# Quantised cross-attention: transposing the softmax weights by DMA inside SBUF, with score pieces of 1536 keys and value loads on GpSimd's queue

## The diff under test

- The TensorE transposes, their PSUM tensor, their identity and the copies out of PSUM on VectorE and ScalarE are gone. SyncE issues one transposing DMA per piece, `qa_r` (112 x 1536 fp16, SBUF) to `qa_rT` (12 blocks of 128 x 112, SBUF): 8 per query tile, 64 in all.
- Scores, scaling, exponentials and products all go in pieces of 1536 keys. `qa_t` has nine buffers, `qa_r` three and `qa_rT` four, each of one piece. The products of a piece are put three pieces behind the scores of the tile after it.
- The loads of the values move from SyncE's to GpSimd's queue; load n+2 is issued once part n is scaled. The loads of the other keys and their scales stay on SyncE's queue, between the transposes of tile 2; `L2_wp`, `L2_bp` and the context load come before those of tile 1, the weights `L2` before those of tile 7.
- The last step of a tile's output on VectorE comes a tile later, and VectorE waits for the products itself.

```diff
-UNIT, PIECE, KROW = 1024, 2048, 128
+UNIT, KROW = 1536, 128
...
-TSLOTS, RSLOTS, TTSLOTS = NP + 1, 3, 3
+TSLOTS, RSLOTS, TTSLOTS = NU + 1, 3, 4
+LAG = 3
...
         @block.sync
+            def turn(m):
+                i, u = divmod(m, NU)
+                sp.wait_ge(sem["qa_exped"], m + 1)
+                if m >= TTSLOTS:
+                    sp.wait_ge(sem["qa_pv"], m - TTSLOTS + 1)
+                n = len(chunks(u))
+                sp.dma_start_transpose(rT[:, m % TTSLOTS, 0:n, :], r[:, m % RSLOTS, 0:n * KROW])\
+                  .then_inc(turned[m % TTSLOTS], 16)
...
+            for i in range(NTILE):
+                if i == 1:
+                    sp.dma_start(core.wp[:, :, :], dram["L2_wp"]).then_inc(signal(core, "pj_loaded").sem, 16)
+                    sp.dma_start(core.bp[:, :], dram["L2_bp"]).then_inc(signal(core, "pj_loaded").sem, 16)
+                    load_ahead(core, sp)
+                if i == NTILE - 1:
+                    sp.wait_ge(sem["qa_v_ready"], HALVES * NVP)
+                    load_weights(core, sp, "L2")
+                for u in range(NU):
+                    if i == TILES - 2:
+                        other_half(u)
+                    turn(i * NU + u)
...
         @block.gpsimd
+            def load(n):
+                half, k = divmod(n, NVP)
+                if n >= 2:
+                    pool.wait_ge(sem["qa_v_ready"], n - 1)
...
+                pool.dma_start(vst[:, n % 2, 0:c1 - c0, :], src).then_inc(v_loaded[n % 2], 16)
...
+            load(0)
+            load(1)
...
+                if n + 2 < HALVES * NVP:
+                    load(n + 2)
...
         @block.tensor
-            def turn(i, u):
...
-                    last = pe.transpose(pt[0:rows(c), n % 2, j * TR:(j + 1) * TR], r[:, piece % RSLOTS, at:at + rows(c)],
-                                        ident_h[0:TR, 0:TR])
...
-            def products(i, u):
-                n = i * NU + u
-                pe.wait_ge(sem[("qa_even_out", "qa_odd_out")[n % 2]], n // 2 + 1)
+            def products(m):
+                i, u = divmod(m, NU)
+                pe.wait_ge(turned[m % TTSLOTS], 16 * (m // TTSLOTS + 1))
...
+            total = NTILE * NU
+            for s in range(total + NU + LAG):
+                if s + 1 < total:
+                    scores(s + 1)
+                if s >= NU + LAG:
+                    products(s - NU - LAG)
+                if s >= 2 * NU and s % NU == 4:
+                    spread_sums(s // NU - 2)
...
         @block.vector
-            def turned_out(i, u):
...
         @block.scalar
-                if piece >= RSLOTS:
-                    act.wait_ge(sem["qa_turned"], (piece - RSLOTS) // NP * NU + ((piece - RSLOTS) % NP + 1) * 2)
...
+                if m >= RSLOTS:
+                    k = m - RSLOTS
+                    act.wait_ge(turned[k % TTSLOTS], 16 * (k // TTSLOTS + 1))
```

More of the change, by code:

```diff
@@ L1070, in tensor @@
             turn(q - 2, 1)
-UNIT, PIECE, KROW = 1024, 2048, 128
-NU, NP, NKC = -(-KEYS // UNIT), -(-KEYS // PIECE), -(-KEYS // KROW)
+UNIT, KROW = 1536, 128
+NU, NKC = -(-KEYS // UNIT), -(-KEYS // KROW)
 UCH = UNIT // KROW
-TSLOTS, RSLOTS, TTSLOTS = NP + 1, 3, 3
-OUT_ON_VECTOR = {1: (0,), 2: (1,), 4: (3,), 6: (5,), 8: (7,), 11: (11,)}
-OUT_ON_SCALAR = {2: (2,), 3: (4,), 4: (6,), 5: (8, 9, 10)}
+TSLOTS, RSLOTS, TTSLOTS = NU + 1, 3, 4
+LAG = 3
 VPART = 12
@@ L1090, in stage_quantised_attention @@
     nc, dram = core.nc, core.dram
-    names = ("qa_scored", "qa_maxed", "qa_top", "qa_bias", "qa_exped", "qa_turned", "qa_even_out", "qa_odd_out", "qa_pv",
-             "qa_v_ready", "qa_summed", "qa_inverted", "qa_dz", "qa_zb", "qa_zb_out", "qa_own", "qa_own_sum", "qa_out", "qa_vcol", "qa_vcol_out", "qa_rows")
+    names = ("qa_scored", "qa_maxed", "qa_top", "qa_bias", "qa_exped", "qa_pv", "qa_v_ready", "qa_summed", "qa_inverted", "qa_dz",
+             "qa_zb", "qa_zb_out", "qa_own", "qa_own_sum", "qa_out", "qa_vcol", "qa_vcol_out", "qa_rows")
     sem = {n: nc.alloc_semaphore(name=n) for n in names}
@@ L1095, in stage_quantised_attention @@
     other_loaded = [nc.alloc_semaphore(name=f"qa_other_loaded{j}") for j in range(4)]
+    turned = [nc.alloc_semaphore(name=f"qa_turned{j}") for j in range(TTSLOTS)]
     width = lambda u: min(UNIT, KEYS - u * UNIT)
@@ L1100, in stage_quantised_attention @@
         sb = lambda n, s, d: st.enter_context(nc.sbuf_tensor("qa_" + n, s, d))
-        t = sb("t", [TR, TSLOTS, PIECE], F32)
-        r = sb("r", [TR, RSLOTS, PIECE], FP16)
-        rT = sb("rT", [KROW, TTSLOTS, UCH * TR], FP16)
+        t = sb("t", [TR, TSLOTS, UNIT], F32)
+        r = sb("r", [TR, RSLOTS, UNIT], FP16)
+        rT = sb("rT", [KROW, TTSLOTS, UCH, TR], FP16)
         vst = core.values_place.rearrange("p (a c d) -> p a c d", a=2, d=128)
@@ L1109, in stage_quantised_attention @@
         top, bias = sb("top", [TR, 2], F32), sb("bias", [TR, 2], F32)
-        z = sb("z", [TR, 2, NP], F32)
+        z = sb("z", [TR, 2, NU], F32)
         rz, over = sb("rz", [TR, 1], F32), sb("over", [TR, 1], F32)
@@ L1115, in stage_quantised_attention @@
         out, out_q = sb("out", [128, QT, HH], F32), sb("out_q", [128, QT], F32)
-        ident_h = sb("ident_h", [128, 128], FP16)
         ps = st.enter_context(nc.psum_tensor("qa_ps", [TR, 2, UNIT], F32))
-        pt = st.enter_context(nc.psum_tensor("qa_pt", [KROW, 2, 1024], FP16))
         pv = st.enter_context(nc.psum_tensor("qa_pv_ps", [128, 2, 512], F32))
@@ L1123, in _, with other_half @@
         def _(sp):
[L1124 to L1143, removed]
+            def turn(m):
[6 more added lines that the diff above has]
+                  .then_inc(turned[m % TTSLOTS], 16)
+            def other_half(u):
                 sp.wait_ge(sem["qa_maxed"], (TILES - 1) * NU + u + 1)
@@ L1150, in _ @@
                 sp.dma_start(core.key_scale[0:TR, at], spread(dram["scales"][HH:H2, at], 0, QT)).then_inc(other_loaded[u % 4], 16)
[L1151 to L1154, removed]
+            sp.dma_start(same_head[:, :], dram["same_head"]).then_inc(sem["qa_rows"], 16)
+            for i in range(NTILE):
[10 more added lines that the diff above has]
+                    turn(i * NU + u)
         @block.gpsimd
         def _(pool):
+            def load(n):
+                half, k = divmod(n, NVP)
+                if n >= 2:
+                    pool.wait_ge(sem["qa_v_ready"], n - 1)
+                dims = slice(half * 128, (half + 1) * 128)
+                c0, c1 = k * VPART, min((k + 1) * VPART, KEYS // KROW)
+                src = dram["v"][c0 * KROW:c1 * KROW, dims].rearrange("(c p) d -> p c d", p=KROW)
+                pool.dma_start(vst[:, n % 2, 0:c1 - c0, :], src).then_inc(v_loaded[n % 2], 16)
+                if k == NVP - 1:
+                    pool.dma_start(vst[0:rows(NKC - 1), n % 2, c1 - c0, :], dram["v"][c1 * KROW:KEYS, dims])\
+                        .then_inc(v_loaded[n % 2], 16)
+            load(0)
+            load(1)
             for n in range(HALVES * NVP):
@@ L1172, in _, with scores @@
                 last.then_inc(sem["qa_v_ready"], 1)
+                if n + 2 < HALVES * NVP:
+                    load(n + 2)
         @block.tensor
         def _(pe):
-            def scores(i, u):
-                n = i * NU + u
-                if n >= 2:
-                    pe.wait_ge(sem["qa_maxed"], n - 1)
+            def scores(m):
+                i, u = divmod(m, NU)
+                if m >= 2:
+                    pe.wait_ge(sem["qa_maxed"], m - 1)
                 if i >= TILES:
@@ L1183, in scores @@
                 for at in range(0, width(u), 512):
-                    m = min(512, width(u) - at)
-                    last = pe.matmul(ps[:, n % 2, at:at + m],
+                    n = min(512, width(u) - at)
+                    last = pe.matmul(ps[:, m % 2, at:at + n],
                                      core.q_block[:, half, q0:q0 + QT, :].rearrange("p q h -> p (q h)"),
-                                     core.key_int[:, u * UNIT + at:u * UNIT + at + m], start=True, stop=True)
+                                     core.key_int[:, u * UNIT + at:u * UNIT + at + n], start=True, stop=True)
                 last.then_inc(sem["qa_scored"], 1)
-            def turn(i, u):
[L1191 to L1196, removed]
-                    last = pe.transpose(pt[0:rows(c), n % 2, j * TR:(j + 1) * TR], r[:, piece % RSLOTS, at:at + rows(c)],
-                                        ident_h[0:TR, 0:TR])
-                last.then_inc(sem["qa_turned"], 1)
-            def products(i, u):
-                n = i * NU + u
-                pe.wait_ge(sem[("qa_even_out", "qa_odd_out")[n % 2]], n // 2 + 1)
+            def products(m):
+                i, u = divmod(m, NU)
+                pe.wait_ge(turned[m % TTSLOTS], 16 * (m // TTSLOTS + 1))
                 if i % TILES == 0:
@@ L1210, in products @@
                 for j, c in enumerate(chunks(u)):
```

(53 more changed lines are left out.)

## What the kernel has to compute

```python
q = (x @ Wq + bq).reshape(1, B * N, H, hd)
kv = (cond @ Wkv + bkv).reshape(1, -1, 2, H, hd)
k, v = (kv[:, :, 0], kv[:, :, 1])
...
q = _fq_sym(q, axis=-1)      # rounded to steps of max/127
k = _fq_sym(k, axis=-1)
v = _fq_sym(v, axis=2)
attn = jnp.einsum('bhqd,bhkd->bhqk', q, k)
attn = jax.nn.softmax(attn.astype(jnp.float32), axis=-1)
attn = _fq_unsigned(attn, axis=-1)   # rounded to steps of max/255
out = jnp.einsum('bhqk,bhkd->bhqd', attn, v)
return out @ Wp + bp
```

## Where the time went without the edit

| | before |
|---|---|
| time, median of 3 runs | 679.79 us |
| profiled execution, slowest core (core 1) | span 679.3 us |
| granted TensorE clock, mean | 0.899 of full speed |
| busy in the span: PE, DVE, ACT, POOL | 555.2, 488.9, 279.4, 191.4 us |
| first score matmul to last exponential piece | 297.6 to about 486 us |
| PE scores, transposes, products (L1185, L1197, L1211) | 70.4, 59.2, 57.3 us |
| DVE scaling, DVE copies (L1262, L1283) | 112.4, 28.3 us |
| ACT exponentials, ACT copies (L1362, L1370) | 98.2, 37.9 us |
| POOL scaling of values (L1168) | 53.3 us |
| moved by DMA, over the whole span | 87.78 MB, mean 129 GB/s |

### Its profile

The page is one execution under the profiler, slowest core; times in us unless marked ns, Lnnn a source line. Parts: engine busy times, 40 slices in busy tenths (PEclk is TensorE's granted clock), DMA queues, the critical chain, the costliest instruction groups (busy, mean ns, idle before and its releaser), DMA issues. The chain is left out here.

```text
span 679.3 us, 9768 instructions; the slowest of 8 cores (664.8 to 679.3 us)
## 1 busy us (share of the span) xinstructions
PE 555.2 (82%) x3489; PEld 367.5 (54%) x3489; DVE 488.9 (72%) x967; ACT 279.4 (41%) x450; POOL 191.4 (28%) x106
## 2 busy tenths in 40 slices
PE   3896779999998898548778877598779975999888
PEld 2364536545565665413656555476757623788524
DVE  3689957996489999858779959398558555786042
ACT  1223222322221322204679958489636474343021
POOL 0424323422234565207610207500023243000000
PEclk9899879999999999855789969699769996799879
DMA  8955224978344666444645996400050102940000
GB/s 233 285 169 159 78 65 116 268 231 277 89 110 135 171 192 192 117 119 117 182 132 126 229 240 162 141 17 2 2 196 2 62 1 63 302 181 1 0 1 3
DMA packets 66231, 87.78 MB, mean 129 GB/s; under 512 B 5580, under 2 KB 54027, under 8 KB 65928
## 3 DMA queue, kind: packets, MB, share of 16 engines
q1 hardware_dynamic: 66184, 87.17, 44.3%
HBM read 70.96 MB, written 16.19 MB: 128 GB/s over the span
## 5 line engine op out<-in xcount | busy, mean ns | idle before, releaser
L1042 PE MATMUL kv_ps<-kv_wp,kv_cp 128*125 128x512 f32 x576 | 156.7, 414 | 20.1 <-DVE kv_cp L892 11.4
L1262 DVE CUSTOM_DVE_ANT_0 qa_t<-qa_ps,key_scale 112x1024 f32<-112x1024 f32 x96 | 112.4, 1191 | 29.8 <-PE qa_ps L1185 29.7
L1042 PEld LDWEIGHTS kv_ps<-kv_wp,kv_cp 128*125 128x125 f32 x576 | 103.7, 191 | 55.1 <-DVE kv_kv L905 17.8
L1362 ACT ACTIVATE qa_r<-qa_t,qa_bias,q_scale 112x2048 f16<-112x2048 f32 (+1 forms) x48 | 98.2, 2046 | 19.1 <-DVE qa_bias L1273 18.8
L960 POOL TENSOR_TENSOR kv_cp<-kv_ct,kv_cp 128x1000 fp32r<-128x1000 f32 x23 | 55.8, 2426 | 134.7 <-ACT kv_cp L993 134.7
L1185 PE MATMUL qa_ps<-key_int,q_block 128*112 128x512 bf16 x192 | 70.4, 457 | 18.0 <-PEq L797 9.5
L1168 POOL TENSOR_TENSOR qa_vh<-place,v_over 128x1536 f16<-128x1536 f32 (+1 forms) x16 | 53.3, 3346 | 88.0 <-PE qa_pv_ps L1211 43.8
L905 DVE TENSOR_TENSOR kv_kv<-kv_ps,kv_bias 125x512 f32<-125x512 f32 x96 | 64.6, 673 | 15.6 <-PE kv_ps L1042 15.2
L1211 PE MATMUL qa_pv_ps<-qa_rT,qa_vh 128*128 128x112 f16 x752 | 57.3, 226 | 18.8 <-POOL qa_vh L1168 10.5
L1197 PEld LDWEIGHTS qa_pt<-qa_ident_h,qa_r 112*128 112x128 f16 x752 | 50.1, 107 | 36.3 <-ACT qa_r L1362 14.6
L1197 PE MATMUL qa_pt<-qa_ident_h,qa_r 112*128 112x112 f16 x752 | 59.2, 228 | 9.6 <-ACT qa_r L1362 7.9
(11 more groups left out here) (323 smaller groups left out, 841.1 us busy)
## 6 DMA issues: line engine op xcount, KB each, us to landing
kv_ct<-in_ctxT SPq DMA_DIRECT2D x24, 500.0 KB, 5.8
v_dram<-kv_kv SPq DMA_DIRECT2D x24, 448.0 KB
place<-v_dram SPq DMA_DIRECT2D x14, 768.0 KB, 6.2
key_scale<-in_L1w SPq DMA_DIRECT2D x4, 1536.0 KB, 10.1
key_scale<-scales_dram SPq DMA_DIRECT2D x12, 437.5 KB
key_scale<-scales_dram SPq DMA_DIRECT2D x11, 448.0 KB
place<-in_L1w SPq DMA_DIRECT2D x2, 1536.0 KB, 15.5
place<-in_L3w SPq DMA_DIRECT2D x2, 1536.0 KB, 17.8
```

What stands on the lines that cost most here:

```text
L1042: last = pe.matmul(self.ps[0:CH, m % KV_BANKS, :], self.cp[:, q % 2, x, k, c * CH:(c + 1) * CH], self.wp[:, y, k, :], start=((k, x, y) == ...
L1262: dve.tensor_tensor_reduce(out=t[:, piece % TSLOTS, at:at + m], in0=ps[:, n % 2, 0:m], in1=core.key_scale[0:TR, u * UNIT:u * UNIT + m], sc ...
L1362: act.activation(r[:, piece % RSLOTS, 0:m], t[:, piece % TSLOTS, 0:m], ACT.Exp, bias=bias[:, i % 2:i % 2 + 1], scale=core.q_scale[:, i:i + ...
```

## Timing with the edit

The edit cost 11.8% of the run time.

The kernel became slower. The median of 5 runs is 761.39 us, that of the kernel before, run beside it, 678.79 us; the ratio is 1.118, with a 95% interval of 1.113 to 1.124. Three runs in this document, in which one die showed a lower clock than the other, stand in no ratio: 792.6 us of the changed kernel (the median of its other four is 759.6), 710.7 us of the kernel before, and 699.8 us of the last experiment.

A forecast was written before the change was run, and what follows sets the result against it. The prediction took the transposing DMAs, 20 us per query tile, to keep the stage from gaining 35 us. From 680 us it added 22 for key loads, subtracted 16 for values and added 6 for weights: 692 us, range 650 to 770.

The forecast's parts named there:

- no gain from the faster engines: Whole stage: eight transposes per query tile last 20 us, as long as a tile does now, so 35 us are not gained.
- the values give 16 us back: GpSimd's value loads: no longer queued behind key loads, they return some 16 of the 22.4 us GpSimd waited.
- The speed of a transpose: Each 344 KB transposing DMA: 2.5 us estimated as likely, against 1.5 us at the best rate in the rows.
- the rival at 1.5 us: Transposes at copy rate gain 35 us, about 657 us in all; no own chance, faster by over 1% had 0.34.
- Key loads ahead of transposes, 22 us: Tile fetching the other half's keys: each transpose with its loads takes 6.1 to 7.9 us, not 2.5; plus 22 us.
- 14 us of it would be absorbed: Same tile: of 36 us added over eight pieces, the three buffers of exponentials absorb about 14.
- Weights before the last tile, 6 us: End of the stage: the weights loaded ahead of the last tile cost about 6 us.

The follow-up runs named there:

- the last experiment: The kernel before the change with only its value loads moved to GpSimd's queue; 686.13 us in one run, against 679.02 us of the kernel before beside it.

## Looking back

### Why the prediction was wrong

The prediction of 692 us had the direction right and a seventh of the size: +12 us forecast, +82.6 measured. Its sum was: no gain from the faster engines, 22 us for key loads queued ahead of transposes, 16 us back from values that no longer queue behind the keys, 6 us for weights before the last tile. It had no term for transposes and the loads of another queue in flight together.

**The main cause.** The value loads were put on GpSimd's queue, where they share the DMA engines with the transposes, and on some cores the two stretch each other. On the slowest core, in 63 us beside the second half's values, the DMA engines' packets took 1.25 times the time there was (those in flight overlap) and moved 102 GB/s; a transpose landed after 18.9 us instead of 3.7, its packets of about 250 bytes took 88 ns instead of 23, and ScalarE, with three buffers of exponentials, waited for it. With the same value loads issued from SyncE's queue between the transposes, the kernel took 716.2 us instead of 761.4, and that query tile 30.8 us instead of 63.7. That move is 45 of the 83 us lost. With the values there and the key loads on GpSimd's queue in their place, the tile with the key loads rose from 32.6 to 51.4 us, on all eight cores to 42.2 or more, and the kernel to 735.2 us. With ordinary copies in place of the transposes, still on two queues, the tile beside the values took 24.4 us at 233 GB/s and the kernel 724.7 us. It takes both, the transposing DMAs and a second queue at work. Both together don't always do it: in the same execution, with the same code, four of the eight cores passed that tile in 22.8 to 25.5 us, and one of them moved 250 GB/s. The time counts the slowest core, and that was another one in each of four executions; the mean core lost about 60 us, and the move gave 23 of them back.

**The step that failed: the values give 16 us back.** The prediction took the 22.4 us that GpSimd waited for values in 40 us of the kernel before as mostly avoidable, and took avoided waiting as time won. After the change GpSimd waited 38.3 us in the 60 us beside the second half's values, and the sign was wrong: 45 us lost where 16 were to be won. Even without transposing DMAs nothing was won. With the value loads alone moved to GpSimd's queue in the kernel before, GpSimd waited 10.6 us for values instead of 30.6, and that kernel took 686.1 us in its one run, against 679.0: two tiles won 7 us in the mean of the cores and three others lost 18.

**The other 37 us.** With the values on SyncE's queue the kernel was still 37 us slower than before. The first two tiles lost 14.6 us (61.2 instead of 46.6), for which the sum had no term: the first half's values and the weights loaded ahead now pass through the same engines as the transposes. The two tiles with the keys lost 18.6 us, the tile with the second half's values 5.5, and the end of the stage 8.4; two tiles won 10.0. This part is much the same on all cores (701.1 to 716.2 us in one execution). For the keys, leaving them out and the run with ordinary copies show that their bytes, in the same engines as the transposes, are the cause. For the first two tiles that is argued from busy DMA engines alone, and the end has its own reasons, told below.

**The speed of a transpose was taken too low, and it mattered little.** The prediction guessed 2.5 us for each and so no gain. With the transposes alone on the DMA engines, a query tile took 15.8 us, one transpose every 2 us, and VectorE's scaling set the pace; the rival at 1.5 us was nearer. But only the sixth tile in part and the seventh had them alone. With both values and keys of the second half left out, two tiles more fell to 15.9 us and the kernel took 686.4 us, still no less than before, though some 12 us of that are a tile in which GpSimd scaled old values without a pause. The steps that VectorE paced saved 2 to 10 us each and were spent elsewhere.

**Key loads ahead of transposes, 22 us: the mechanism was right, the size near.** With the second half's values gone already, leaving out its keys brought 29 us (715.6 to 686.4). Among the key loads eight transposes were issued 5.7 us apart, somewhat under the 6.1 to 7.9 us forecast; what was too optimistic is that 14 us of it would be absorbed. Against 2 us apart when alone that is 30 us over eight, and all of it was paid: these loads reached into the next tile, and the two took 32.1 and 29.8 us, 30 more than two tiles of 15.8.

**Weights before the last tile, 6 us: the wait was there, the size too small.** One exponential waited 8.1 us behind them, and the part of the stage after the last scores grew from 17.9 to 28.4 us, by 10.5. TensorE's clock may add to it: the granted clock was 1.00 (2.4 GHz) until 540 us, while scores ran, and 0.50 (1.2 GHz) from 541 us on, when they had ended. Twelve products took 1.30 us there instead of 0.75. How the 10.5 us divide between the two isn't shown.

What stays open: which part of the DMA path the two kinds fight over, and why the extent differs between cores running the same code (709.7 to 753.9 us in one execution; from 440 to 460 us core 0 moved 250 GB/s and core 7 124). The trace shows longer packets, not what held them. ScalarE's queue was not tried as the second one.

The Trainium skill, page DMA: Bandwidth & Descriptors, section Rules for kernel authors, says that spreading DMAs over SyncE, ScalarE and GpSimd does not help bandwidth, because all run on the same 16 engines and interleave. This case agrees and goes further: with a transposing stream among them it cost the slowest core 45 us. In the section Back-pressure in remote DMA the same page says that a stalled write also stalls the other queues of its DMA engine. That would fit packets of both queues growing at once, but is said of transfers between cores, and no run here shows that it is what happens.

### What to carry to other kernels

Moving work from a busy engine to the DMA engines is only a gain if these have room in the same stretch: look at their share tile by tile, not over the span, where 44% hid stretches of 97% in the kernel before. Keep transposing DMAs and the loads that run beside them on one queue, in the order in which they are needed, rather than put the loads on GpSimd's; a free queue is not free bandwidth. Look at all cores, too: here the fastest core hid the trouble, with 709.7 us beside 753.9. When a stretch shows the DMA share at its top and the GB/s at half of what other stretches reach, look for two kinds of transfer in flight at once before cutting bytes.

### What the hardware showed that was not expected

- A transposing DMA of 344 KB inside SBUF lands after 3.4 us at the least and 3.7 us as a rule when alone, and a stream of them kept up with one every 2 us, 160 to 176 GB/s, with the DMA engines 92 to 102% busy. The Trainium skill, page Advanced Engine Details and Errata, section X-Bar Transpose (TRN2), calls such transfers as fast as regular ones, with 350 to 400 GB/s expected. The measurement is lower: the stream reached 176 GB/s between 520 and 540 us, at engines that the trace shows full.
- The same packets of about 250 bytes took 23 ns alone, 88 ns beside value loads of a second queue and 96 ns beside key loads of one, and the landing went from 3.7 us to 18.9 and, at the longest, 36.4 us. On another core, in the same execution as the 88 ns, they took 22 ns beside the same value loads.
- Two queues of ordinary transfers shared the same engines at 233 GB/s, which is as much as one queue reached (234 GB/s before, 240 GB/s with transposes and values in one queue).
